# Windowed attention, eight cores: v rows renumbered token first, eight pieces instead of sixteen, x loaded ahead of v

### Which function is being tuned?

```python
WS = (8, 8); HEADS = 8; DH = 64; SHIFT = (4, 4); SCALE = DH ** (-0.5)
x: (4, 192, 192, 64) float32, 32 groups
def _L0_conv_ref(x, Wq, Wkv, Wo, bo, pos_emb):
    x = jnp.roll(x, shift=(-4, -4), axis=(1, 2))
    x_inp = x.reshape(nw, 64, c)
    q = x_inp @ Wq
    k, v = jnp.split(x_inp @ Wkv, 2, axis=-1)
    q = q.reshape(nw, HEADS, L, DH) * SCALE   # k and v likewise, a plain reshape
    sim = jnp.einsum('bhid,bhjd->bhij', q, k) + pos_emb
    attn = softmax(sim, axis=-1)
    out = jnp.einsum('bhij,bhjd->bhid', attn, v)
    out = out.reshape(nw, L, HEADS * DH) @ Wo + bo
    return jnp.roll(out.reshape(b, h, w, c), shift=(4, 4), axis=(1, 2))
result = x + _L0_conv_ref(_gn(x), ...)        # _gn: group normalisation
```

### Which lines change?

The row of v_sb in a window is numbered token first (8 t + s becomes the partition of token t, slice s, for both windows), so that a piece takes one slice of all 128 partitions to every eighth partition: 8 pieces of 192 KB a step for 16 of 96 KB, three in flight. The columns of the scores get the same order: VectorE reads PSUM with a step of 8 elements while it adds the positions, whose table is ordered to match on the host. Both halves of x are issued ahead of the v pieces.

```diff
--- before.py
+++ after.py
@@ -52,8 +52,7 @@
 SIDE = WIN * SET_TOK
 STEP_X = 2 * SIDE
 PAIRS = 4
-V_PIECES = WIN * SLICES
-V_FLYING = 4
+V_FLYING = 3
 PARTS = ((0, 0), (1, 0), (0, 1))
 CORNERS = ((0, 0), (1, 1), (0, 1), (1, 0))
 
@@ -231,8 +230,8 @@
 
         def wait_turned(eng, steps):
 
-            for turned in v_turned:
-                wait(eng, turned, 16 * steps * V_PIECES // V_FLYING)
+            for i, turned in enumerate(v_turned):
+                wait(eng, turned, 16 * len(range(i, SLICES * steps, V_FLYING)))
 
         def of_pair(slot, half):
             return 2 * slot + half + 1
@@ -269,20 +268,17 @@
                 sp.dma_start(out[step], y_sb[:, step % 2].rearrange("p a n -> p (a n)")).then_inc(
                     y_stored[step % 2], 16)
 
-            def turn_v(step, first, last):
-
-                if first == 0:
-                    wait_read(sp, ("v", step, LAST_PART["v"]))
-                    if step >= 2:
-                        wait_filled(sp, ("o", TILES * (step - 1) - 1))
-                for piece in range(first, last):
-                    w, s = divmod(piece, SLICES)
+            def turn_v(step):
+
+                wait_read(sp, ("v", step, LAST_PART["v"]))
+                if step >= 2:
+                    wait_filled(sp, ("o", TILES * (step - 1) - 1))
+                for s in range(SLICES):
+                    piece = SLICES * step + s
                     turned = v_turned[piece % V_FLYING]
-                    wait(sp, turned, 16 * ((V_PIECES * step + piece) // V_FLYING))
-                    to = w * L + s * UNIT_TOK
-                    sp.dma_start(v_sb[to:to + UNIT_TOK, step % 2].rearrange("p h a b d -> p h (a b d)"),
-                                 v_tok[w * L:(w + 1) * L, step % 2, s].rearrange("p a b d -> p (a b d)")).then_inc(
-                                     turned, 16)
+                    wait(sp, turned, 16 * (piece // V_FLYING))
+                    sp.dma_start(v_sb[s:P:SLICES, step % 2].rearrange("p h a b d -> p h (a b d)"),
+                                 v_tok[:, step % 2, s].rearrange("p a b d -> p (a b d)")).then_inc(turned, 16)
 
             for ch in range(CHUNKS):
                 if ch >= STAGES:
@@ -294,23 +290,20 @@
                 load_x(step, 1)
             load_residual(0)
             load_residual(1)
-            turn_v(0, 0, V_PIECES)
+            turn_v(0)
 
             for step in range(STEPS):
                 if step + XBUF < STEPS:
                     sp.wait_ge(xn_made, step + 1)
                     load_x(step + XBUF, 0)
+                    load_x(step + XBUF, 1)
                 if step >= 1:
                     if step + 1 < STEPS:
                         if step >= 2:
                             wait_read(sp, ("out", step - 2))
                         load_residual(step + 1)
                 if step + 1 < STEPS:
-                    turn_v(step + 1, 0, V_PIECES // 2)
-                if step + XBUF < STEPS:
-                    load_x(step + XBUF, 1)
-                if step + 1 < STEPS:
-                    turn_v(step + 1, V_PIECES // 2, V_PIECES)
+                    turn_v(step + 1)
                 if step >= 1:
                     wait_read(sp, ("out", step - 1))
                     store_y(step - 1)
@@ -588,6 +581,7 @@
                 read_k(("k", 0, n))
 
             def add_positions(slot, w):
+
                 if not is_slot(slot):
                     return
                 use = ("s", slot)
@@ -595,8 +589,10 @@
                 if slot == 0 and w == 0:
                     dve.wait_ge(pos_made, 1)
                 wait(dve, sub_made, of_pair(slot - 1, w))
-                nc.vector.tensor_tensor(s_pos[:, w], banks_of(use)[w][:, :].rearrange("p (h j) -> p h j", h=HEADS),
-                                        pos_up[:, :, :], ALU.add).then_inc(free_of(use), 1)
+                nc.vector.tensor_tensor(s_pos[:, w].rearrange("p h (t s) -> p h t s", s=SLICES),
+                                        banks_of(use)[w][:, :].rearrange("p (h s t) -> p h t s", h=HEADS, s=SLICES),
+                                        pos_up[:, :, :].rearrange("p h (t s) -> p h t s", s=SLICES),
+                                        ALU.add).then_inc(free_of(use), 1)
 
             def maxima(slot, w):
                 if not is_slot(slot):
@@ -850,7 +846,7 @@
 
 def by_slice(pos):
     grid = pos.reshape(HEADS, UNIT_TOK, SLICES, UNIT_TOK, SLICES)
-    return grid.transpose(2, 1, 0, 4, 3).reshape(L, HEADS, L)
+    return grid.transpose(2, 1, 0, 3, 4).reshape(L, HEADS, L)
 
 
 def kernel(x, L0_conv_Wq, L0_conv_Wkv, L0_conv_Wo, L0_conv_bo, L0_conv_pos_emb):
```

### What does the profiler show before the change?

How to read it: one execution, slowest core, us unless ns; L and a number is a source line. 1 busy time by engine, 2 the same in 40 slices (tenths; PEclk the granted TensorE clock), 3 DMA queues, 4 the chain that set the end, 5 groups by cost and what they waited for, 6 DMA issues and landing times.

```text
span 760.6 us, 36683 instructions; the slowest of 8 cores (747.0 to 760.6 us)
## 1 busy us (share of the span) xinstructions
PE 527.0 (69%) x16380; PEld 427.1 (56%) x16380; DVE 392.8 (52%) x765; ACT 424.7 (56%) x847; POOL 381.7 (50%) x390
## 2 busy tenths in 40 slices
PE   0067296596587596668765877968859768568986
PEld 0035275476465475556554755846647647457774
DVE  3846256356355365374372644643725536437761
ACT  1056375575566565556645655646646556466753
POOL 0016174474474474455544744735546446456682
PEclk9999798998889988979978977778777799898997
DMA  9935544544545446456445554364354543544451
GB/s 258 311 91 80 92 67 93 78 85 96 76 80 102 74 80 103 56 85 105 69 76 76 80 100 70 82 91 75 79 78 78 94 82 71 105 62 76 99 81 30
DMA packets 45917, 69.73 MB, mean 92 GB/s; under 512 B 6208, under 2 KB 43072, under 8 KB 45760
## 3 DMA queue, kind: packets, MB, share of 16 engines
q1 hardware_dynamic: 44064, 66.08, 47.9%
q10 hardware_dynamic: 1696, 1.31, 0.7%
HBM read 24.90 MB, written 4.72 MB: 39 GB/s over the span
## 4 chain that ended last, share of the span: by engine, by line
DMA 45%; PE 36%; SPq 7%; DVE 5%; issue 5%; ACT 1%; POOL 0%; DVEq 0%; ACTq 0%
DMA v_sb<-v_tok 24%; DMA x_in<-x_steps 17%; PE ring L706 8%; PE ring L754 8%; PE ring L740 8%; SPq L283 7%; PE ring L773 7%; DMA k_sb<-x_ch 4%; DVE s_pos L598 4%; PE ring L693 3%; PE ring L790 1%; DVE stats L546 1%; ACT v_tok L454 0%; DVE w_qkv L542 0%; POOL xs L335 0%
## 5 line engine op out<-in xcount | busy, mean ns | idle before, releaser
L345 POOL TENSOR_TENSOR e_in<-s_pos,row_max 128x512 f32<-128x512 f32 x144 | 148.1, 1043 | 223.5 <-DVE row_max L605 220.0
L754 PE MATMUL ring<-ident,probs 128*128 128x128 f32 x576 | 98.8, 327 | 131.3 <-DVE s_pos L598 130.2
L754 PEld LDWEIGHTS ring<-ident,probs 128*128 128x128 f32 x576 | 78.2, 167 | 143.0 <-issue 136.2
L706 PE MATMUL ring<-xs,w_qkv 64*64 64x192 f16 x4608 | 138.9, 261 | 25.2 <-issue 24.5
L483 ACT ACTIVATE pt_sb<-ring 128x512 f32<-128x512 f32 x144 | 81.0, 608 | 128.7 <-PE ring L754 128.7
L364 POOL TENSOR_TENSOR probs<-e_sb,row_inv 128x512 f32<-128x512 f32 x144 | 147.2, 1043 | 0.8 <-PE ring L773 0.8
L706 PEld LDWEIGHTS ring<-xs,w_qkv 64*64 64x64 f16 x4608 | 109.2, 115 | 43.2 <-issue 41.1
L454 ACT ACTIVATE v_tok<-ring 128x512 f32<-128x512 f32 x144 | 78.1, 597 | 76.3 <-PE ring L693 65.6
L569 DVE TENSOR_SCALAR xn<-x_in,gn_tab 128x768 f32<-128x768 f32 x24 | 16.3, 679 | 185.0 <-DMA x_in<-x_steps 181.3
L740 PE MATMUL ring<-k_sb,q_sb 64*64 64x64 f32 x4608 | 100.3, 244 | 11.6 <-issue 11.2
L740 PEld LDWEIGHTS ring<-k_sb,q_sb 64*64 64x64 f32 x4608 | 93.6, 158 | 24.0 <-issue 23.8
(11 more groups left out here) (38 smaller groups left out, 319.5 us busy)
## 6 DMA issues: line engine op xcount, KB each, us to landing
v_sb<-v_tok SPq DMA_DIRECT2D x384, 96.0 KB
k_sb<-x_ch SPq DMA_DIRECT2D x18, 512.0 KB, 8.4
x_in<-x_steps SPq DMA_DIRECT2D x48, 192.0 KB, 5.6
res<-x_out SPq DMA_DIRECT2D x24, 192.0 KB, 4.7
out<-y_sb SPq DMA_DIRECT2D x24, 192.0 KB, 4.8
w_f<-wkv ACTq DMA_DIRECT2D x2, 256.0 KB, 10.0
w_f<-wq ACTq DMA_DIRECT2D x2, 128.0 KB, 8.2
pos_raw<-pos ACTq DMA_DIRECT2D x2, 128.0 KB, 7.2
```

What stands on the lines that cost most here:

```text
L345: pool.tensor_tensor(e_in[:, w], s_pos[:, w], row_max[:, w, :, None].broadcast_to([P, HEADS, L]), ALU.subtract).then_inc(sub_made, 1)
L706: last = mm(banks_of(use)[st][w * DH:(w + 1) * DH, s * SET_TOK:(s + 1) * SET_TOK], w_qkv[r, w_part, col:col + DH], xs[r, step % 2, x_part, ...
L754: last = nc.tensor.transpose(banks_of(use)[half][:, h * P:(h + 1) * P], probs[:, slot % 2, half * HALF + h].rearrange("p w j -> p (w j)"), ...
```

### How fast was the old version?

| | us |
|---|---|
| median of 3 runs | 765.16 (764.24 to 768.28) |
| profiled execution, its own time | 762.39 |
| its span, slowest core (1) | 760.6 |
| spans of the other cores | 747.0 to 759.1 |
| granted TensorE clock, mean of the cores | 0.858 to 0.897 |
| PE, DVE, ACT, POOL busy, core 1 | 527.0, 392.8, 424.7, 381.7 |

### Did it help?

Change in run time: -23.3%.

| | before | after |
|---|---|---|
| median, us | 766.72 (764.24 to 768.93, 4 runs) | 589.54 (583.38 to 590.30, 4 runs) |
| ratio | | 0.7672 (0.7613 to 0.7731) |
| slowest core's span, us | 760.6 (core 1) | 581.6 (core 5) |
| PE busy, us | 527.0 | 472.2 |
| rest of the span on PE, us | 233.6 | 109.4 |

A forecast was written before the change was run, and what follows sets the result against it. A loop of waits over SyncE's queue was taken to bound the steady part: 765 less 130 is 635, plus some 27 for new waits net of clock gives 662 us; range from no new wait to half the gain given back.

The forecast's parts named there:

- the transposes' wait for the positions: TensorE's transposes waiting in 21 steps, about 6.2 us each; nearly all of the 130.2 us was to go.
- TensorE would become the bound: After the wait for x goes, TensorE limits the step, with small issue gaps, bank order and softmax chain latency.
- +27 us: Added to 635 us for new waits on TensorE, net of the better clock: 1.3 us a step.
- The clock had been noted: After TensorE's wait the clock stood at 0.50, between 448 and 452 us; no separate time was given for it.
- v pieces were a bystander: Turning v on SyncE's queue: estimated 19 of 30 us for all sixteen pieces, needed a step later, no wait expected.
- the stepped read might cost up to twice: VectorE's addition from the bank, 92.4 us in 144; if doubled, VectorE busy 19 us a step, below TensorE's 23.3.
- The rival: Three pieces in flight turn v so slowly that TensorE waits for v_sb: 31 us a step, about 785 us; no chance given.

### Why was the prediction right in direction and wrong in size?

The main cause: SyncE's queue set the step, because x landed late behind v pieces that landed slowly, and TensorE waited 130.2 us for what hung on x. The change cured both: that wait is gone, and TensorE ran at full clock, its busy time 54.8 us shorter. With x ahead alone the kernel took 636.4 us, with the new pieces and x still between them 601.8, with both 589.5, against 766. The gains of the parts alone, 129 and 164 us, do not add up, as each removes the same wait of TensorE (1.7 and 5.4 us are left of it).

- That the transposes' wait for the positions, 130.2 us, would go: right. It isn't in the list of after. The rest of the span on TensorE fell by 124.2 us (233.6 to 109.4).
- That TensorE would become the bound: right, its products are 77% of the chain that ended last.
- That +27 us should be added for new waits, net of the better clock: wrong, and this is the step that failed. Since the transposes' wait was 130.2 us and the idle time fell by 124.2, the other idle time of TensorE grew by 6.0 us (its stops with no releaser from 47.0 to 56.5), and its busy time fell by 54.8 us (527.0 to 472.2), with the same number of instructions. Net it is -48.8. With that in the place of +27 the sum is 765 - 130 - 49 = 586, where 589.5 was measured; this is an account of the two profiles, and no test of it.
- The clock had been noted (0.50 behind the wait) and not priced. The clock record of the slowest core before has 163.5 us at half speed, in 25 stretches, about one for each step; after, 7.7 us. It also has 140.3 us at 0.8125, and after none. Some 14 of the 54.8 us are an estimate for that part: before, the four cores without this value were busy 510.1 to 515.3 us on TensorE, the four with it 525.8 to 527.4. The eight transposes behind the wait took 1.94 us, and take 1.02. With x placed behind all new pieces, TensorE's transposes waited 79.5 us, 110.2 us stood at half speed, busy time was 503.7 and the kernel took 670.4 us: wait and time at half speed go down together. The Trainium skill, "TensorE: Matmul & The Clock Gate", Part 1, says that the gate follows how busy TensorE has lately been. For the half speed the trace agrees: 25 stretches of it beside 21 waits before, 3 without the wait after. The clock's price by itself stays open: filling the gap with idle products raised the clock from 0.86 to 0.90 on the cores before to 0.89 to 0.96 and left the time at 0.998 (0.9927 to 1.0033) of before, but the filler was as long as the gap, and 0.8125 took the place of much of the half speed.
- That v pieces were a bystander that would bring no wait: right for the new pieces, and wrong as a picture of the change: alone they bring 164 us, and x alone 129. The forecast took bytes and pieces in flight for the cost of turning v. The cost lay in where a piece lands. To 8 partitions side by side a packet of the queue took 0.171 us on average; to 8 partitions 8 apart, with size and number of pieces the same, 0.098 us, and the time went from 636.4 to 594.5 us. In pieces of 192 KB it was 0.146 us side by side (656.2 us) and 0.081 us apart (589.5 us). The size of a piece, with the numbering new, was worth 5 us at most, inside the spread of the runs (586.6 to 606.9 us at 96 KB). With x out of their way, slow landings did not cost by waits for v, which TensorE had for 3.7 us with x moved alone. What the traces show in their place is stops of TensorE where its next block of instructions is due: 81.1 us with x moved alone, 57.8 with pieces of the same size in the new numbering, 95.6 with 192 KB side by side, 56.5 with the whole change. Busy time at a lower clock comes on top, 488.7 us with x moved alone against 472.2.
- Rates over the turning were 70 GB/s (8 side by side), 99 (8 apart), 113 (16 side by side) and 155 (16 apart). The Trainium skill, "SBUF — State Buffer", section "Door 1: The DMA port swizzle", lets four neighbouring partitions, and the four that lie 32 further on, share one port; by that page I estimate that these pieces reach 2, 4, 4 and 8 ports. The order of the rates agrees, though the two with 4 ports differ (99 and 113). With 8 rows, the DMA share stayed near 0.5 while v turned, with 16 it reached 0.9 and more. "DMA: Bandwidth & Descriptors" of the Trainium skill, section "Why a DMA increments its semaphore by 16 and not by 1", says that a DMA takes the largest number of engines up to 16 that divides the outermost sizes of both sides, here 8 and 16; the shares agree. Ports and engines were not told apart further.
- That the stepped read might cost up to twice: it cost nothing, 682 ns for 683.
- The rival, v turned so slowly that TensorE waits and the step is 31 us, did not happen: v went out in 8.2 us of a 21.6 us step.

### What carries over to other kernels?

When a gap of TensorE goes, count the clock behind the gap as well as the gap: find the stretches at half speed and what they cost in busy time. Two parts of a change that act on one wait don't add up, so run each alone before either is given the credit. For a DMA that gathers or scatters rows inside SBUF, the number of destination partitions and their spacing can matter more than the size of the piece; the time of a packet in the DMA view shows it. When TensorE stops with no releaser, compare the ends of its stops with the packets of the instruction queue.

### What did the runs show of the hardware that was not expected?

- The queue's packets, eight of nine with 1,536 bytes, took 0.081, 0.098, 0.146 or 0.171 us on average, by how many partitions a piece went to and how far apart these lay.
- With v going to 16 partitions side by side TensorE had stops that no semaphore explains, at places about 125 products apart, up to 2.31 us each in the stretch shown: 95.6 us in all, where the turning itself fitted into the step, against 56.5 us with the partitions 8 apart. The link to the fetch of instructions rests on the count, 254 instructions a packet, and on the times: 67 of 70 stops end 1.0 to 2.0 us after such a packet.
- The granted clock had a third value, 0.8125, in long stretches on some cores of some runs (140.3 us on the slowest core before, none after, 156.1 us with the rows side by side). At it the eight transposes took 1.21 us, where they take 1.02 at 1.00. It came in pairs of neighbouring cores (0 and 1, 4 and 5 before; 2 and 3 with the rows side by side). With idle products in TensorE's gap it grew to 308.4 us on the slowest core. No run here shows what sets it.
